# Layer 3's neighbour sums: hidden rows loaded two groups ahead, and path weights moved to the head of each tile

### What is the reference?

```python
# h: (3125, 256), hidden = silu(silu(silu(rbf @ M1) @ M2) @ M3): (E, 64), made earlier
tpw = (hidden @ M4).reshape(-1, 4, C)            # path weights of each edge, C = 64
x0, x1 = up0[snd], up1[snd]                      # gathered rows of the sender
m0e = tpw[:, 0] * x0 * sh0[:, None] + tpw[:, 3] * jnp.einsum('ecx,ex->ec', x1, sh1) * inv3
m1e = tpw[:, 1][:, :, None] * x0[:, :, None] * sh1[:, None, :] + tpw[:, 2][:, :, None] * x1 * sh0[:, None, None]
msg0 = jax.ops.segment_sum(m0e, rcv, num_segments=n)
msg1 = jax.ops.segment_sum(m1e, rcv, num_segments=n)
```

### What was edited?

In the load queue, the hidden rows of groups 0 and 1 are issued at the start, and those of group g + 2 right behind the one-hot matrix of group g. In TensorE's order, `path_weights(g + 2, t)` stands ahead of `sums(g, t)` for every t; before, none stood at tile 0, one stood behind tiles 1, 2, 3, 5, 6 and 7, and two behind tile 4.

```diff
-                for g in range(NG):
+                def fetch_hidden(g):
                     if g >= 2:
                         sp.wait_ge(s_tp, B * (g - 1))
                     sp.dma_start(hid[g % 2][:], hidden[g]).then_inc(s_hid[g % 2], 16)
+
+                for g in range(2):
+                    fetch_hidden(g)
+                for g in range(NG):
                     if g >= 2:
                         sp.wait_ge(s_mm, B * (g - 1))
                     sp.dma_start(OH[g % 2][:], onehots[g]).then_inc(s_oh[g % 2], 16)
+                    if g + 2 < NG:
+                        fetch_hidden(g + 2)
...
-                behind = ((), (0,), (1,), (2,), (3, 4), (5,), (6,), (7,))
+                behind = ((0,), (1,), (2,), (3,), (4,), (5,), (6,), (7,))
...
                 for g in range(NG):
                     for t in range(B):
-                        sums(g, t)
                         if g + 2 < NG:
                             for w in behind[t]:
                                 path_weights(g + 2, w)
+                        sums(g, t)
```

### What did one profiled run look like?

How to read it: one execution, slowest core, us unless ns; L and a number is a source line. 1 busy time by engine, 2 the same in 40 slices (tenths; PEclk the granted TensorE clock), 3 DMA queues, 4 the chain that set the end, 5 groups by cost and what they waited for, 6 DMA issues and landing times. The chain is left out here.

```text
span 7574.8 us, 77612 instructions
## 1 busy us (share of the span) xinstructions
PE 4525.4 (60%) x16520; PEld 2986.2 (39%) x16521; DVE 3772.9 (50%) x8912; ACT 2578.7 (34%) x7759; POOL 3268.4 (43%) x3234
## 2 busy tenths in 40 slices
PE   1003665492666577659941003775999688998366
PEld 1001443351333344336621003664777445555234
DVE  7214777106455655531227887666211455555752
ACT  1002554111444344323313553433333344444121
POOL 4777774101677377301135775775000254443000
PEclk8555666696898788769965556887899778777677
DMA  3104222221556344320012002553000133333000
GB/s 106 35 20 48 51 51 33 80 84 40 163 173 168 82 122 122 75 92 30 30 47 24 2 2 57 154 152 95 17 12 4 56 103 105 98 99 91 3 6 20
DMA packets 450159, 521.38 MB, mean 69 GB/s; under 512 B 263115, under 2 KB 337798, under 8 KB 449815
## 3 DMA queue, kind: packets, MB, share of 16 engines
q0 software_dynamic: 146816, 293.58, 15.1%
q1 hardware_dynamic: 303001, 224.17, 10.4%
HBM read 421.19 MB, written 96.14 MB: 68 GB/s over the span
## 5 line engine op out<-in xcount | busy, mean ns | idle before, releaser
L1174 POOL DMA_INDIRECT conv_G<-table,hdr x880 | 832.9, 946 | 490.5 <-issue 219.9
L2760 POOL DMA_INDIRECT sum_G<-table,hdr x440 | 482.2, 1096 | 1243.9 <-POOLq L62 770.0
L1265 PE MATMUL conv_pS<-conv_G,conv_OH 128*125 128x256 f32 x1760 | 637.6, 461 | 359.4 <-issue 195.4
L1232 DVE TENSOR_TENSOR g_acc<-conv_pS,g_acc 125x256 f32 x880 | 373.3, 424 | 509.2 <-PE conv_pS L1265 502.9
L1265 PEld LDWEIGHTS conv_pS<-conv_G,conv_OH 128*125 128x125 f32 x1760 | 310.9, 212 | 679.8 <-issue 334.7
L1201 ACT ACTIVATE conv_G<-conv_G,hdr 128x256 f32<-128x256 f32 x880 | 425.4, 504 | 418.7 <-DMA conv_G<-table,hdr 416.5
L2108 POOL DMA_INDIRECT max_G<-tscore,hdr x440 | 439.8, 999 | 230.5 <-issue 136.7
L823 POOL DMA_INDIRECT att_G<-table,hdr x440 | 467.5, 1063 | 144.3 <-issue 138.1
L2294 POOL DMA_INDIRECT sum_G<-table,hdr x440 | 436.2, 991 | 194.1 <-issue 132.5
L499 POOL DMA_INDIRECT sorted_rows<-front_pay,front_sl x416 | 415.9, 1000 | 209.2 <-issue 126.6
L1017 PE MATMUL att_pS<-att_Wt,att_OH 128*125 128x261 f32 x880 | 379.2, 588 | 159.4 <-DVE att_Wt L898 144.7
(11 more groups left out here) (533 smaller groups left out, 10333.0 us busy)
## 6 DMA issues: line engine op xcount, KB each, us to landing
sum_OH<-onehots SPq DMA_DIRECT2D x110, 500.0 KB, 3.7
onehots<-conv_OH SPq DMA_DIRECT2D x55, 500.0 KB, 3.1
exp_w<-in_L_ffn_w SPq DMA_DIRECT2D x16, 1024.0 KB
f_W<-in_L_ffn_W SPq DMA_DIRECT2D x16, 1024.0 KB
conv_G<-table,hdr POOLq DMA_INDIRECT x880, 2.8
hidden<-conv_hs SPq DMA_DIRECT2D x55, 256.0 KB, 2.7
sum_G<-table,hdr POOLq DMA_INDIRECT x880, 2.9
sum_hid<-hidden SPq DMA_DIRECT2D x55, 256.0 KB, 4.3
```

What stands on the lines that cost most here:

```text
L1174: pool.indirect_dma_start(out=G[u][:], out_offset=None, in_=table, in_offset=bass.IndirectOffsetOnAxis(ap=hdr[:, k * HB + SRC:k * HB + SRC ...
L1232: v.tensor_tensor(a, pS[k % RP][0:P, 0:D], a, ALU.add).then_inc(s_acc, 1)
L1265: pe.matmul(pS[k % RP][0:P, 0:D], OH[g % 2][:, u * P:(u + 1) * P], G[u][:], start=True, stop=True).then_inc(s_mm, 1)
L2760: pool.indirect_dma_start(out=G[g % 3][:, t * GW:t * GW + D], out_offset=None, in_=table, in_offset=bass.IndirectOffsetOnAxis(ap=hdr[:, k ...
```

### What were the times without the change?

| what | value |
|---|---|
| time, median of 3 runs | 7613.41 us (7577.42 to 7642.78) |
| profiled execution | 7576.58 us, span 7574.8 us |
| stretch of layer 3's sums, 6020 to 7010 us | 990.00 us; PE busy 884.71, DVE 535.68, ACT 444.69, POOL 474.71 |
| granted TensorE clock in that stretch | 0.79 |
| 6500 to 6520 us, no idle on PE | PE busy 20.00, x55 matmuls, clock 0.70 |
| 6560 to 6580 us | PE busy 16.78, x64 matmuls, clock 1.00 |
| load of hidden rows (256 KB), issue to landing, median | 4.3 us |

### What was predicted before the run?

TensorE was taken to bound the stretch, busy 884.71 of 990.00 us. 101 us of waiting go, 95 to 138 us come, the clock takes some back: +12 us net, so 7625 us, range 7570 to 7680 us.

### Faster or slower?

Run time went up by 6.1%.

The changed kernel takes 8071.88 us (median, 8068.8 to 8106.06) against 7619.56 us for the kernel before in the same comparison: a ratio of 1.0613, with a 95% interval of 1.0573 to 1.0652. The profiled execution took 8106.06 us, its span is 8104.3 us. In the profile lines PE is TensorE's matmuls, DVE is VectorE, ACT is ScalarE, POOL is GpSimd and SPq is SyncE's load queue.

What follows compares the result with a forecast made beforehand.

Steps and rivals of the forecast that it cites:

- no change as the likeliest outcome: Whole kernel: time within 1% of the kernel before, chance 0.79; faster by over 1% 0.08, slower by over 1% 0.13.
- That the wait for the hidden rows goes: TensorE, each group: the load gets a whole group's time in the new queue, so 101 us of waiting go.
- That a wait for VectorE comes at the head of each group: TensorE, first path weights: wait for VectorE's PQ product, 1.8 to 2.6 us in 53 groups, 95 to 138 us.
- the two waits nearly cancel: TensorE's stretch: 101 us go and 95 to 138 us come, a loss of -6 to +37 us.
- That the clock takes some of the loss back: TensorE's stretch: a looser stretch gets a higher clock (1.00 against 0.70 without idle); +12 us taken as net loss.
- The strongest way to the other side: VectorE reaches PQ sooner or TensorE stays longer at full clock; half the old wait saved, about 7563 us; no separate chance.

### Why was the prediction wrong?

The prediction was 7625 us, within 7570 to 7680 us, and no change as the likeliest outcome. The measured time is 8071.88 us, 6.13% over the kernel before.

**Main cause.** The new order of TensorE holds its granted clock at 0.50 (1.2 GHz) in nearly the whole of layer 3's sums, where it was 0.79 in the mean before. With the changed order and the low clock a group is 8 tiles of 3.15 us, which are 25.2 us, and a wait of 1.93 us, 27.14 us in all, against 17.8 us before; the stretch grew by 472.4 us. A kernel with TensorE's order put back and only the load queue changed took 7344.45 us, 3.4% less than the kernel before, with the clock at 1.00; a kernel with the order alone took 8226.39 us.

**That the wait for the hidden rows goes: right.** The prediction said that issuing the load two groups ahead frees the 101 us that TensorE waited for it. In the changed kernel no steady group waits for it. With the queue alone changed, the wait of 2.22 us per group shrank to 0.1 us.

**That a wait for VectorE comes at the head of each group: right, and right in size.** The first path weights of a group follow the last sums, and need VectorE's add, its load of the block numbers and its PQ product. Forecast were 1.8 us at the low and 2.6 us at the full clock; the changed kernel has 1.93 us at the low one, and a kernel that reached the full one with the same head of group has 2.64 us. Taking this wait away alone, with path weights behind the sums, gave 7973.0 us, 99 us less. Against the 101 us that the queue saved, the two waits nearly cancel, as forecast.

**That the clock takes some of the loss back: this step failed.** The prediction read the granted clock as a quantity that falls with TensorE's busy share, from two windows (20.00 of 20 us busy at 0.70, 16.78 of 20 us at 1.00), and took it as a small correction in favour. It was the largest term, and a loss. Which of the two was cause was left open in these windows: one at the full clock gets more work done and is idle more. The trace of the kernel before already showed more. Of the 48 waits for the hidden rows, 40 were followed by a fall of the clock, 0.2 to 2.2 us behind the wait. Of the 40 rises, 36 came right behind the one place where the path weights of two tiles, 3 and 4, stood together, and the others where the sums of tiles 0 and 1 stood back to back or just behind. The new order evens out just these two places, so nothing lets the clock rise, and puts a wait into each group, which throws it down.

These runs bear it out:

- What the rise needs is not a stretch without idle. With one path weights product behind each tile's sums, TensorE was busy for 1290.00 of 1290.00 us at 0.50.
- Sums of two tiles back to back do it. With tile 4 left without path weights and two of them given to tile 5, and the head of the group as in the change, the clock rose in the second of the two tiles in most groups, and the kernel took 7826.21 us, 246 us less.
- The wait throws it down. There, 1.7 us of work behind each wait of 2.64 us the clock fell again. In a kernel that ran 10 groups in the old order, the last 116 us of them at 1.00, and then switched to the new one, it fell within the second product behind the first wait (2.02 us) and was at 0.50 for the next 1122 us.
- It is the 64-row products between full-row ones. With path weights products of all 128 rows (their values were then sums of two tiles) in the even order, the clock was 0.96 and the kernel took 7352.44 us, with 2.8 us of idle in each group.

**A term that the prediction put at nothing.** The products for the path weights of tiles 0 to 3 work on rows 0 to 63 of the loaded hidden rows, and those of tiles 4 to 7 on rows 64 to 127. Where the order before put tiles 3 and 4 together, the two products ran at the same time: four instructions (x4) took 1.23 us, as long as the 1.22 us of two. A rise of the clock in the kernel before shows it, with the shorter durations from 6064.02 us on:

```profile
6058.71 1.22 PE L2811 MATMUL sum_pT<-sum_W,sum_hid 64*128 64x256 f32 x2
...
6061.85 1.23 PE L2811 MATMUL sum_pT<-sum_W,sum_hid 64*128 64x256 f32 x4
6063.01 1.22 PE L2822 MATMUL sum_pS<-sum_M,sum_OH 128*125 128x256 f32 x2
6064.02 0.99 PE L2824 MATMUL sum_pS<-sum_PQ,sum_OH 128*125 128x256 f32 x2
6064.94 0.70 PE L2811 MATMUL sum_pT<-sum_W,sum_hid 64*128 64x256 f32 x2
```

The new order gives this overlap up. At the low clock a tile is 3.15 us with path weights and 1.70 us without (6509.20 to 6510.90 us in the kernel before), so a group of the old order is 7 x 3.15 + 1.70 = 23.75 us of work and one of the new order 25.2 us. By this estimate 53 x 1.45 = 77 us of the loss, at the low clock, are the lost overlap. The rest, some 390 us, is the clock, as the two waits cancel.

**What stays open.** Whether the number of rows counts for the clock, or the pauses that 64-row products bring: the full-row products took the pauses away too (the step to the next product 0.86 us instead of 1.15 us at the low clock). For the rows speaks the pair above: its step of 1.16 us to the next product is that of a single 64-row product, but it uses all 128 rows, and the clock rose behind it. No run separates the two. Nor did a run enter the even order at the full clock without a wait, so it is not shown whether the order alone would have lost it.

The strongest way to the other side in the prediction, that even spacing leaves TensorE longer at full clock, was the reverse of what happened.

The Trainium skill, in "TensorE: Matmul & The Clock Gate", section "What's actually happening", says that "the default state is throttled, and activity releases the throttle". The traces agree in that the clock rose in this stretch while TensorE worked, and fell in or right behind its waits. But they disagree with reading activity as the busy share of the profile: 100% busy for 1290 us went at 0.50, and 80% busy (477.62 of 600 us) at 0.96. Here the measurement decides.

### What carries over to other kernels?

A reordering of matmuls that leaves their number and shapes alone and adds no wait can still nearly double a stage's time. With the new queue and the old order the stretch took 696.9 us, and 1349.2 us with one path weights product behind each tile's sums. So before moving products, mark in the trace where the granted clock rises and falls, and what TensorE did before each, and keep the places that raise it. A mean clock of 0.79 is a mix of two levels, and a change can turn the mix into all of one of them, so it can be the largest term there is. Look also for products that share their time with a neighbour (x4 in the time of x2), since moving one of them away costs its whole length. Two edits that each look harmless should be timed apart: the load queue alone was worth 3.4%, and with the order that came with it the kernel was 6.1% slower than before.

### What did the runs show of the hardware?

- TensorE stayed at a granted clock of 0.50 for 1290 us while the profile had it busy without a break, in a repeating order of one 64-row and two full-row products.
- A product of two instructions with 64 rows took 1.22 us at the low clock, and the step to the next full-row product was 1.15 us. With all 128 rows the product took 1.06 us and the step 0.86 us. At the full clock the steps were 0.43 us with 128 rows (6067.27 - 6066.84, in the lines below) and 0.62 us with 64 rows (6504.36 to 6504.98 us in the kernel with the load queue alone). Halving the rows of a product made it dearer here, not cheaper.
- Two 64-row products on different halves of the rows ran at the same time: 1.23 us for both against 1.22 us for one at the low clock. Two on the same half, tiles 4 and 5, ran one after the other, 1.13 us for both against 0.70 us for one at the full clock.
- Idle waits of 1.4 to 2.9 us were followed by a fall from the full clock in 40 of 48 cases in the kernel before, and waits of about 2.65 us in 41 of 41 with the new head of group. With full-row products, waits of 2.8 us were followed by one in 13 of 52 cases, and cost little of it (0.96 in the mean).

```profile
6066.84 0.59 PE L2817 MATMUL sum_pT<-sum_W,sum_hid 128*128 128x256 f32 x2
6067.27 0.59 PE L2828 MATMUL sum_pS<-sum_M,sum_OH 128*125 128x256 f32 x2
```
